# Moving the gates of a GRU step one gap later in a fused GRU and RK4 kernel

## The chip, the cores and the metric

One NeuronCore of a Trainium2 chip runs the whole kernel. The metric is the device time of one execution in microseconds, as the median over runs. TensorE, the matrix engine, is called PE in the profile; VectorE is DVE, ScalarE is ACT, GpSimd is POOL, and SP issues the transfers.

## The reference

Two recurrences run one after the other over 64 time steps, for a batch of 64 and a width of 512. The input `x` has the shape [64, 64, 512]; the state starts from `cond`.

The first recurrence is a GRU cell:

```
gi = x_t @ W_ih + b_ih          gh = h @ W_hh + b_hh
r = sigmoid(i_r + h_r)          z = sigmoid(i_z + h_z)
n = tanh(i_n + r * h_n)         h = (1 - z) * n + z * h
x1_t = x_t + h
```

The second is a Runge-Kutta step of fourth order of an oscillator network, driven by `x1_t`, with four stages per time step. Each stage needs one product with the 512 x 512 coupling matrix:

```
dq = q - q**3/3 - p + drive + tanh(q) @ coupling.T + bias
dp = 0.08 * (q + 0.7 - 0.8 * p)
out_t = x1_t + q after the four stages, with q and p clipped to +-20
```

The GRU does not depend on the oscillator, so the cell of step t+1 can be computed while the oscillator does step t.

## The kernel before

Everything lies transposed: the 512 units are 4 blocks (K = 4) of 128 partitions, and the batch of 64 is the free dimension, so a state is a tile of 128 x 256. To keep float32 accuracy with 16-bit matmuls, each factor is split into a high and a low part of 16 bits (`th_hi`, `th_lo`, `h_hi`, `h_lo`, and so on), and each product is three products: high by low weights, high by high, low by high. A coupling product is thus 48 matmuls of 64 columns, and it needs `th_lo` only for its last 16. The recurrent gates of a step are 96 matmuls for r and z (`gates_rz`, the last 32 of them need `h_lo`) and 48 for n (`gates_n`). The input projection `gi` is done for 4 steps at a time: 12 pieces of 12 matmuls of 256 columns for each group of 4 steps, three pieces (36 matmuls) in each step from 1 to 58.

A time step is four stages. In stage s, PE makes coupling product s; DVE reads it from PSUM in `stage_q(t, s)` and makes the next q; ACT makes `tanh`, then `tanh_hi` (the high half) and then `square`; PE can then start the next product. Between the end of product s and the start of product s+1 there is a gap, which PE fills with work of the GRU. Before the change the gaps hold:

- behind product 0: 18 matmuls of the projection
- behind product 1: the other 18
- behind product 2: the first 72 of the 96 matmuls of `gates_rz(t + 2)`
- behind product 3: the last 24, and the 48 of `gates_n(t + 2)`

The cell of step t+1 is spread over the other engines in step t. ACT does `gate_rz` in stage 0 and `gate_n` and `gate_z` in stage 1. DVE does `cell_n_rh` in stage 0 (L747) and `cell_n_in` at the start of stage 1 (L753). POOL then runs a chain of additions and products: `cell_d`, `cell_z`, `cell_h`, `cell_x1` and `cell_drive` (L1154 to L1177); the last one waits for `h_lo_ready` (L1204). `drive` is what the next time step's oscillator is driven by: DVE needs it in `start_e(t + 1)` (L1013), which stands just ahead of `stage_q(t, 3)`. ACT splits the new h in stage 2 and DVE makes `h_lo` just ahead of `stage_q(t, 2)`.

Each engine works its instructions strictly in the order of its program (`step` at L501, L684, L1069 and L1192), and waits on semaphores where it needs another engine's result. Nothing but this order and these waits decides when something runs. `size_x(t + 14)`, `split_x_hi` and `split_x_lo` prepare the input of later steps; `size_x` runs up to step 49, `split_x` up to step 54, the projection up to step 58.

In the profile L741 is the helper `fma`, L744 is `tt`, L345 all products of 64 columns and L399 the projection. Of the rows of L741, `q<-ps_rk` and `q_raw<-ps_rk` are `stage_q`, `h_lo<-h` is `split_h_lo`, `n_in<-ps_own` is `cell_n_in`, `q_sum<-q,q_step` is `end_q_sum` and `e_raw<-b_state,drive` is `start_e`. L750 is `cell_n_rh`, L826 `size_x`, L988 `clip_q`. L616, L620 and L624 are `tanh`, `tanh_hi` and `square`. On POOL, `h_minus_n<-h,n_gate` is `cell_d`, `ring<-ring,h` is `cell_x1`, `drive<-ring,rk_bias` is `cell_drive`, and `xs_lo<-xs_scaled,xs_hi` is `split_x_lo`.

Of the kernel before, what the change touches and what calls it, by code (L numbers as in the profile page):

```python
# [31 lines left out]
CHUNK = 4  # L32
# [5 lines left out]
SIZES_AHEAD = 14  # L38
# [3 lines left out]
def gru_rk4_kernel(nc, x_in, cond_in, wih_in, whh_in, cpl_in, bih_in, bhh_in, bias_in, out):  # L42
# [4 lines left out]
    K = 4  # L47
# [10 lines left out]
    with ctx:  # L58
# [275 lines left out]
        def _(pe):  # L334
# [164 lines left out]
            pe.wait_ge(cpl_lo_ready, K)  # L499

            def step(t):  # L501
                more_gates = t + 2 < T
                more_pieces = projects(t)
                first = first_piece(t)
                coupling(t, 0)
                if t == 0:
                    gates_rz(1, 64)
                    gates_n(1)
                    pe.wait_ge(xs_hi_ready, 2 * CHUNK)
                    pe.wait_ge(xs_lo_ready, 2 * CHUNK)  # L510
                    project(M3, 0, 2 * 3 * K)
                if more_pieces:
                    pe.wait_ge(xs_hi_ready, CHUNK * ((first + 2) // M3 + 1))
                    pe.wait_ge(xs_lo_ready, CHUNK * ((first + 2) // M3 + 1))
                    project(first, 0, 18)
                coupling(t, 1)
                if t == 0:
                    project(M3 + 2, 0, 4 * 3 * K)
                if more_pieces:
                    project(first, 18, 36)  # L520
                coupling(t, 2)
                if more_gates:
                    gates_rz(t + 2, 0, 72)
                coupling(t, 3)
                if more_gates:
                    gates_rz(t + 2, 72)
                    gates_n(t + 2)
            for t in range(T):
                step(t)

# [1 line left out]
        def _(act):  # L532
# [151 lines left out]
            def step(t):  # L684
                more_cells = t + 1 < T
                more_gates = t + 2 < T
                more_pieces = projects(t)
                first = first_piece(t)
                if t > 0:
                    tanh(t, 0)  # L690
                    tanh_hi(t, 0)
                    square(t, 0)
                if more_cells:
                    gate_rz(t + 1)
                if more_gates:
                    seed_rz(t + 2)
                tanh(t, 1)
                tanh_hi(t, 1)
                square(t, 1)
                if more_cells:  # L700
                    gate_n(t + 1)
                    gate_z(t + 1)
                if more_pieces:
                    store_gi(first)
                if t == 0:
                    store_gi(M3)
                    store_gi(M3 + 1)
                if more_gates:
                    seed_n(t + 2)
                if t == 0:  # L710
                    store_gi(M3 + 2)
                    store_gi(M3 + 3)
                tanh(t, 2)
                tanh_hi(t, 2)
                square(t, 2)
                if more_cells:
                    split_h_hi(t + 1)
                for u in splits_x(t):
                    split_x_hi(u)
                if t == 0:  # L720
                    store_gi(M3 + 4)
                if more_pieces:
                    store_gi(first + 1)
                tanh(t, 3)
                tanh_hi(t, 3)
                square(t, 3)
                if t == 0:
                    store_gi(M3 + 5)
                if more_pieces:
# [9 lines left out]
        def _(dve):  # L739
# [7 lines left out]
            def cell_n_rh(u):  # L747
                dve.wait_ge(n_summed, u + 1)
                dve.wait_ge(rz_ready, u + 1)
                nc.vector.scalar_tensor_tensor(out=part, in0=rz[:, 0:KB], scalar=1.0, in1=ps_n[:, 0:KB],  # L750
                                               op0=ALU.add, op1=ALU.mult).then_inc(n_rh_ready, 1)

# [28 lines left out]
            def stage_cube(t, s):  # L781

                dve.wait_ge(sq_ready, 4 * t + s + 1)
                if s == 1:
# [284 lines left out]
            def step(t):  # L1069
# [5 lines left out]
                if t > 0:  # L1075
                    split_tanh_lo(t, 0)
                    stage_cube(t, 0)

                if more_cells and t > 0:
                    cell_n_rh(t + 1)  # L1080
                stage_b(t, 0)
                stage_q(t, 0)

                if t == 0:
                    stage_y(0, 1)
                    seed_e(0, 2)
                    for u in range(2 * CHUNK, SIZES_AHEAD):
                        size_x(u)
                    cell_n_rh(1)
                if more_cells:  # L1090
                    cell_n_in(t + 1)
                if t > 0:
                    stage_y(t, 1)
                    seed_e(t, 2)
# [4 lines left out]
                stage_b(t, 1)  # L1099
                stage_q(t, 1)  # L1100

                c = sizes_chunk(t)
                stage_y(t, 2)
                if c is not None:

                    scale_x(c, 0)
                seed_e(t, 3)
                split_tanh_lo(t, 2)
                stage_cube(t, 2)
                if c is not None:  # L1110
                    scale_x(c, 1)
                sum_b(t, 2)
                stage_base(t, 2)
                if c is not None:
                    scale_x(c, 2)
                if more_cells:
# [7 lines left out]
                if t + SIZES_AHEAD < T:  # L1124
# [6 lines left out]
                    start_e(t + 1)  # L1131
                stage_q(t, 3)
                clip_q(t)
            for t in range(T):
                step(t)

        @block.gpsimd
        def _(pool):
# [53 lines left out]
            def step(t):  # L1192
                more_cells = t + 1 < T
                if t >= 1:
                    pool.wait_ge(y_ready, 3 * t + 1)
                    add_out(t - 1)
                step_q(t)
                if more_cells:
                    cell_d(t + 1)
                    cell_z(t + 1)  # L1200
                    cell_h(t + 1)
                    cell_x1(t + 1)
                if more_cells:
# [41 lines left out]
```

## Time and profile before

| | |
|---|---|
| median of 3 runs | 943.44 us (941.43 to 944.72) |
| span of the profiled execution | 941.9 us |
| PE busy | 900.1 us, 96% |
| DVE busy | 885.6 us, 94% |
| ACT busy | 681.2 us, 72% |
| POOL busy | 363.1 us, 39% |
| chain that ended last | PE 88%, DVE 6%, waiting of no visible cause 3%, ACT 2% |

The span of the profiled execution lies within the times of the runs, 1.5 us under their median. From about 60 to 870 us PE is busy all the time; before that lies the preparation of the weights, and after it five steps in which no projection is left to do. DVE is nearly as full as PE.

### The profile page before, as it was taken

The numbers are of one execution on the slowest core, as the hardware profiler recorded it, in microseconds if no ns is written. First come the engines' busy times: TensorE is split into PE (matmuls) and PEld (weight loads), VectorE is DVE, ScalarE is ACT, GpSimd is POOL, SyncE is SP. The second block draws the span as 40 slices with busy tenths as digits, with TensorE's granted clock in tenths as the row PEclk, the third lists the DMA queues.
The fourth block names the chain that finished last, engine by engine and source line by source line (L and its number), as shares of the span: only waits on it lengthen the run. The fifth ranks groups of instructions, "written<-read, shape, count | busy, mean of one in ns | idle before, by whom it ended". The sixth has DMA issues, their size and how long they took to land.

```text
span 941.9 us, 55551 instructions
## 1 busy us (share of the span) xinstructions
PE 900.1 (96%) x23917; PEld 863.1 (92%) x23917; DVE 885.6 (94%) x2376; ACT 681.2 (72%) x1670; POOL 363.1 (39%) x505
## 2 busy tenths in 40 slices
PE   5899999999999999999999999999999999999774
PEld 2689999999999999999999999999999999999764
DVE  7989999999999999999999999999999999999996
ACT  3958777777777777777777777777777777777552
POOL 0014444434434443443444344344434434433331
PEclk9999999999999999999999999999999999999997
DMA  9201111011011101101110110111000000000000
GB/s 345 70 25 32 44 31 37 26 38 32 25 38 32 37 26 37 32 26 38 32 34 29 37 32 26 37 32 32 26 20 22 26 24 17 27 26 20 21 14 13
DMA packets 29332, 35.81 MB, mean 38 GB/s; under 512 B 3616, under 2 KB 27936, under 8 KB 28960
## 3 DMA queue, kind: packets, MB, share of 16 engines
q1 hardware_dynamic: 29088, 32.27, 10.7%
q8 instruction: 188, 3.08, 1.4%
q14 instruction: 56, 0.46, 0.2%
HBM read 23.87 MB, written 8.39 MB: 34 GB/s over the span
## 4 chain that ended last, share of the span: by engine, by line
PE 88%; DVE 6%; issue 3%; ACT 2%; DMA 1%; SPq 0%; POOLq 0%; POOL 0%; DVEq 0%; ACTq 0%
PE ps_rk L345 36%; PE ps_gi L399 25%; PE ps_rz L345 18%; PE ps_n L345 9%; PE ps_gi L408 1%; DVE wih_lo L741 1%; DMA gi<-wih_in 1%; DVE q L741 1%; DVE ps_own L787 0%; DVE ps_own L744 0%; DVE whh_lo L741 0%; ACT ps_act L616 0%; ACT th_hi L620 0%; DVE ps_own L741 0%; ACT gi L559 0%
## 5 line engine op out<-in xcount | busy, mean ns | idle before, releaser
L616 ACT ACTIVATE ps_act<-q 128x256 f32<-128x256 f32 x256 | 98.9, 386 | 160.4 <-DVE q L741 159.0
L399 PE MATMUL ps_gi<-xs_hi,wih_hi 128*128 128x256 f16 x720 | 196.3, 273 | 0.3 <-ACT gi L559 0.3
L399 PE MATMUL ps_gi<-xs_lo,wih_hi 128*128 128x256 f16 x720 | 196.3, 273 | 0.0
L399 PE MATMUL ps_gi<-xs_hi,wih_lo 128*128 128x256 f16 x720 | 196.2, 273 | 0.0
L345 PE MATMUL ps_rk<-th_hi,cpl_lo 128*128 128x64 f16 x4096 | 162.1, 193 | 22.7 <-ACT th_hi L620 20.0
L345 PEld LDWEIGHTS ps_rk<-th_hi,cpl_lo 128*128 128x128 f16 x4096 | 144.7, 98 | 26.7 <-issue 23.1
L345 PE MATMUL ps_rk<-th_lo,cpl_hi 128*128 128x64 f16 x4096 | 162.7, 194 | 0.0
L345 PE MATMUL ps_rk<-th_hi,cpl_hi 128*128 128x64 f16 x4096 | 162.3, 193 | 0.0
L345 PEld LDWEIGHTS ps_rk<-th_lo,cpl_hi 128*128 128x128 f16 x4096 | 138.2, 98 | 0.1
L345 PEld LDWEIGHTS ps_rk<-th_hi,cpl_hi 128*128 128x128 f16 x4096 | 138.0, 98 | 0.0
L1142 POOL TENSOR_TENSOR ring<-ring,q 128x256 f32<-128x256 f32 x64 | 46.7, 729 | 217.2 <-DVE ps_own L744 206.7
L741 DVE SCALAR_TENSOR_TENSOR th_lo<-ps_act,th_hi 128x256 f16<-128x256 f32 x256 | 108.2, 423 | 23.0 <-ACT ps_act L624 22.6
L620 ACT ACTIVATE th_hi<-ps_act 128x256 f16<-128x256 f32 x256 | 98.1, 383 | 8.2
L1145 POOL TENSOR_TENSOR q_step<-q 128x256 f32<-128x256 f32 x64 | 46.6, 728 | 148.9 <-DVE q L741 148.9
L559 ACT ACTIVATE gi<-ps_gi,gi_bias,gi_unscale 128x256 f32<-128x256 f32 x184 | 101.5, 553 | 2.9 <-PE ps_gi L399 1.6
L741 DVE SCALAR_TENSOR_TENSOR ps_rk<-ps_own,minus_y,e 128x256 f32<-128x256 f32 x192 | 94.7, 493 | 6.3
L624 ACT ACTIVATE ps_act<-q 128x256 f32<-128x256 f32 x256 | 98.0, 383 | 0.0
L1142 POOL TENSOR_TENSOR drive<-ring,rk_bias 128x256 f32<-128x256 f32 x63 | 38.6, 612 | 111.3 <-DVE h_lo L741 111.3
L787 DVE SCALAR_TENSOR_TENSOR ps_own<-ps_act,q 128x256 f32<-128x256 f32 x192 | 81.1, 422 | 0.0
L345 PE MATMUL ps_rz<-h_lo,whh_hi 128*128 128x64 f16 x2016 | 79.3, 193 | 0.0
L399 PEld LDWEIGHTS ps_gi<-xs_hi,wih_lo 128*128 128x128 f16 x720 | 70.5, 98 | 8.2
L399 PEld LDWEIGHTS ps_gi<-xs_hi,wih_hi 128*128 128x128 f16 x720 | 70.5, 98 | 7.3 <-ACT gi L559 0.4
(174 smaller groups left out, 2059.6 us busy)
## 6 DMA issues: line engine op xcount, KB each, us to landing
ring<-x_in SPq DMA_DIRECT2D x64, 128.0 KB, 2.3
out<-ring SPq DMA_DIRECT2D x64, 128.0 KB, 1.7
xs_raw<-x_in SPq DMA_DIRECT2D x60, 128.0 KB, 2.3
gi<-wih_in SPq DMA_DIRECT2D x4, 768.0 KB, 7.9
whh_raw<-whh_in SPq DMA_DIRECT2D x4, 768.0 KB, 11.4
cpl_raw<-cpl_in SPq DMA_DIRECT2D x1, 1024.0 KB, 15.5
q<-cond_in SPq DMA_DIRECT2D x1, 128.0 KB, 2.0
h<-cond_in SPq DMA_DIRECT2D x1, 128.0 KB, 8.4
```

The lines of the kernel that those rows point to most:

```text
L345: mm = nc.tensor.matmul(ps[:, m * B:(m + 1) * B], w[:, k, w_cols + m * P:w_cols + (m + 1) * P], v[:, k * B:(k + 1) * B], start=False, stop ...
L399: last = nc.tensor.matmul(ps.rearrange("p (j b) -> p j b", j=CHUNK), w[:, k, m * P:(m + 1) * P], v[:, :, k, :], start=(r == 0), stop=(r == ...
L408: nc.tensor.matmul(ps, operand[:, 0:P], operand, start=True, stop=True)
L559: nc.scalar.activation(gi[g // M3 % 2][:, m, :, :].rearrange("p j b -> p (j b)"), piece_place(g), ACT.Identity, bias=gi_bias[:, m:m + 1], ...
L616: nc.scalar.activation(th, q[:, s, :], ACT.Tanh).then_inc(th_ready, 1)
L620: nc.scalar.activation(th_hi[:, :], th, ACT.Copy, scale=TANH_SCALE).then_inc(th_hi_ready, 1)
L624: nc.scalar.activation(sq, q[:, s, :], ACT.Square, scale=(STAGE_DT[s] / 3) ** 0.5).then_inc(sq_ready, 1)
L741: nc.vector.scalar_tensor_tensor(out=dst, in0=a, scalar=c, in1=b, op0=ALU.mult, op1=op1).then_inc(done, 1)
L787: nc.vector.scalar_tensor_tensor(out=cube[:, :] if s == 0 else part, in0=sq, scalar=-OWN[s], in1=q[:, s, :], op0=ALU.add, op1=ALU.mult).th ...
L1142: nc.gpsimd.tensor_tensor(dst, a, b, ALU.add).then_inc(done, 1)
L1145: nc.gpsimd.tensor_tensor(dst, a, b, ALU.subtract).then_inc(done, 1)
```

## The change

The work is the same, matmul for matmul and operation for operation. It is placed otherwise:

- PE: the last 24 matmuls of `gates_rz` and the 48 of `gates_n` for step t+1 now stand behind product 0 of step t (before: behind product 3 of step t-1). The projection stands behind products 1 and 2. The first 72 of `gates_rz(t + 2)` stand behind product 3.
- ACT: `gate_rz` and `seed_rz` move from stage 0 to stage 1; `gate_n`, `gate_z`, a store of the projection and `seed_n` from stage 1 to stage 2; `split_h_hi`, a store and `split_x_hi` from stage 2 to stage 3. The third store moves to stage 0 of the next step.
- DVE: `cell_n_rh` moves from stage 0 to the end of stage 1, `cell_n_in` from stage 1 to stage 2, `split_h_lo` from the end of stage 2 to behind `clip_q` of stage 3, and `size_x` from stage 3 to stage 0.
- POOL: the wait of `cell_drive` for `h_lo` is gone; `drive` follows at once behind `cell_x1`.

```diff
@@ PE, step(t)
                 coupling(t, 0)
+                if more_cells:
+                    gates_rz(t + 1, 64 if t == 0 else 72)
+                    gates_n(t + 1)
+                coupling(t, 1)
                 if t == 0:
-                    gates_rz(1, 64)
-                    gates_n(1)
...
-                    project(M3, 0, 2 * 3 * K)
+                    project(M3, 0, 3 * 3 * K)
                 if more_pieces:
...
                     project(first, 0, 18)
-                coupling(t, 1)
+                coupling(t, 2)
                 if t == 0:
-                    project(M3 + 2, 0, 4 * 3 * K)
+                    project(M3 + 3, 0, 3 * 3 * K)
                 if more_pieces:
                     project(first, 18, 36)
-                coupling(t, 2)
+                coupling(t, 3)
                 if more_gates:
                     gates_rz(t + 2, 0, 72)
-                coupling(t, 3)
-                if more_gates:
-                    gates_rz(t + 2, 72)
-                    gates_n(t + 2)
@@ ACT, step(t): order after square(t, 0)
+                store_gi(first_piece(t - 1) + 2)
+                tanh(t, 1); tanh_hi(t, 1); square(t, 1)
                 gate_rz(t + 1)
                 seed_rz(t + 2)
-                tanh(t, 1); tanh_hi(t, 1); square(t, 1)
+                tanh(t, 2); tanh_hi(t, 2); square(t, 2)
                 gate_n(t + 1)
                 gate_z(t + 1)
                 store_gi(first)
                 seed_n(t + 2)
-                tanh(t, 2); tanh_hi(t, 2); square(t, 2)
+                tanh(t, 3); tanh_hi(t, 3); square(t, 3)
                 split_h_hi(t + 1)
-                split_x_hi(u)
                 store_gi(first + 1)
-                tanh(t, 3); tanh_hi(t, 3); square(t, 3)
-                store_gi(first + 2)
+                split_x_hi(u)
                 keep_b(t + 1)
                 seed_e1(t + 1)
@@ DVE, step(t)
                     stage_cube(t, 0)
-                    cell_n_rh(t + 1)
+                    size_x(t + SIZES_AHEAD)
                 stage_b(t, 0)
                 stage_q(t, 0)
-                    cell_n_in(t + 1)
                 stage_y(t, 1)
...
                 stage_b(t, 1)
+                    cell_n_rh(t + 1)
                 stage_q(t, 1)
                 stage_y(t, 2)
+                    cell_n_in(t + 1)
                 seed_e(t, 3)
...
                 stage_base(t, 2)
-                    split_h_lo(t + 1)
                 stage_q(t, 2)
                 end_q_sum(t)
                 end_b(t)
-                    size_x(t + SIZES_AHEAD)
...
                     start_e(t + 1)
                 stage_q(t, 3)
                 clip_q(t)
+                    split_h_lo(t + 1)
@@ POOL, step(t)
                     cell_x1(t + 1)
-                if more_cells:
-                    pool.wait_ge(h_lo_ready, t + 3)
                     cell_drive(t + 1)
```

Two waits are changed beside this: `cell_n_rh` waits for `base_ready` of stage 1, since it now writes the scratch tile `part` behind it, and the wait of `stage_cube` for `n_in_ready` is at stage 2.

## Rows read from the trace of the kernel before

**Rows 1.** The page: busy us of each engine (share of the span).
```profile
PE 900.1 (96%) x23917; PEld 863.1 (92%) x23917; DVE 885.6 (94%) x2376; ACT 681.2 (72%) x1670; POOL 363.1 (39%) x505
```
**Rows 2.** The chain of waits, early and in the middle: start us, us, what.
```profile
59.36 5.41 PE ps_gi L399 x48
...
71.77 1.40 PE ps_rk L345 x48
...
443.65 1.40 PE ps_rk L345 x48
445.05 1.97 PE ps_gi L399 x18
...
451.78 2.10 PE ps_rz L345 x72
```
**Rows 3.** The page's costliest groups: busy us, mean ns | idle before.
```profile
L345 PE MATMUL ps_rk<-th_hi,cpl_hi 128*128 128x64 f16 x4096 | 162.3, 193 | 0.0
```
**Rows 4.** Busy time by stretch: us, PE, PEld, DVE, ACT, POOL, PEclk, DMA share, GB/s.
```profile
442.00:455.73 13.73, 13.73 (x379) 13.32 (x376) 13.15 (x36) 10.44 (x27) 5.80 (x8) 1.00 0.11 33
...
882.00:895.50 13.50, 10.19 (x343) 10.01 (x340) 12.74 (x34) 8.14 (x22) 4.97 (x7) 1.00 0.08 24
```
**Rows 5.** The timeline, 885 to 900 us: start us, us, instruction, [idle before].
```profile
886.66 0.42 DVE L741 SCALAR_TENSOR_TENSOR th_lo<-ps_act,th_hi 128x256 f16<-128x256 f32 x1
...
888.32 0.48 DVE L741 SCALAR_TENSOR_TENSOR q<-ps_rk,rk_unscale,base 128x256 f32<-128x256 f32 x1
...
889.78 0.63 PE L345 MATMUL ps_rk<-th_hi,cpl_lo 128*128 128x64 f16 x16 [1.80 <-ACT th_hi L620]
...
890.02 0.42 DVE L741 SCALAR_TENSOR_TENSOR th_lo<-ps_act,th_hi 128x256 f16<-128x256 f32 x1 [0.23 <-ACT ps_act L624]
...
891.36 0.48 DVE L741 SCALAR_TENSOR_TENSOR h_lo<-h,scale,h_hi 128x256 f16<-128x256 f32 x1
891.75 0.48 DVE L741 SCALAR_TENSOR_TENSOR q<-ps_rk,rk_unscale,base 128x256 f32<-128x256 f32 x1
...
894.65 0.42 DVE L741 SCALAR_TENSOR_TENSOR e_raw<-b_state,drive 128x256 f32<-128x256 f32 x1
894.99 0.48 DVE L741 SCALAR_TENSOR_TENSOR q_raw<-ps_rk,rk_unscale,base 128x256 f32<-128x256 f32 x1
895.50 0.29 DVE L988 TENSOR_SCALAR q<-q_raw 128x256 f32<-128x256 f32 x1
895.83 0.43 DVE L744 TENSOR_TENSOR ps_own<-q,b_state 128x256 f32<-128x256 f32 x1
...
897.09 0.42 DVE L741 SCALAR_TENSOR_TENSOR th_lo<-ps_act,th_hi 128x256 f16<-128x256 f32 x1
...
898.44 0.48 DVE L741 SCALAR_TENSOR_TENSOR q<-ps_rk,rk_unscale,cube 128x256 f32<-128x256 f32 x1
```
**Rows 6.** The timeline of one step in the middle.
```profile
445.09 0.48 DVE L741 SCALAR_TENSOR_TENSOR q<-ps_rk,rk_unscale,cube 128x256 f32<-128x256 f32 x1
...
447.09 0.73 POOL L1145 TENSOR_TENSOR h_minus_n<-h,n_gate 128x256 f32<-128x256 f32 x1 [0.72 <-ACT n_gate L589]
...
447.97 0.72 POOL L1162 TENSOR_TENSOR z_part<-z_gate,h_minus_n 128x256 f32<-128x256 f32 x1
...
449.65 0.73 POOL L1142 TENSOR_TENSOR ring<-ring,h 128x256 f32<-128x256 f32 x1
...
452.05 0.61 POOL L1142 TENSOR_TENSOR drive<-ring,rk_bias 128x256 f32<-128x256 f32 x1 [1.68 <-DVE h_lo L741]
...
452.28 0.66 DVE L741 SCALAR_TENSOR_TENSOR q_sum<-q,q_step 128x256 f32<-128x256 f32 x1
...
452.62 0.85 POOL L1145 TENSOR_TENSOR xs_lo<-xs_scaled,xs_hi 128x256 f16<-128x256 f32 x1
```
**Rows 7.** All instances of `q_sum`: duration ns min/median/max, first and last start us.
```profile
L741 DVE SCALAR_TENSOR_TENSOR q_sum<-q,q_step x64: 415/661/669, 66.6 to 935.1; 128x256 f32<-128x256 f32 x64
```
**Rows 8.** The timeline of PE near the end of the span.
```profile
925.79 1.04 PE L345 MATMUL ps_rk<-th_lo,cpl_hi 128*128 128x64 f16 x16
```

More of the change, by code:

```diff
@@ L501, in step @@
             def step(t):
+                more_cells = t + 1 < T
                 more_gates = t + 2 < T
@@ L692, in step @@
                     square(t, 0)
+                if t > 1 and projects(t - 1):
+                    store_gi(first_piece(t - 1) + 2)
+                if t == 1:
+                    store_gi(M3 + 5)
+                tanh(t, 1)
+                tanh_hi(t, 1)
+                square(t, 1)
                 if more_cells:
@@ L696, in step @@
                     seed_rz(t + 2)
-                tanh(t, 1)
-                tanh_hi(t, 1)
-                square(t, 1)
+                if t == 0:
+                    store_gi(M3)
+                    store_gi(M3 + 1)
+                tanh(t, 2)
+                tanh_hi(t, 2)
+                square(t, 2)
                 if more_cells:
@@ L705, in step @@
                 if t == 0:
-                    store_gi(M3)
-                    store_gi(M3 + 1)
+                    store_gi(M3 + 2)
+                    store_gi(M3 + 3)
                 if more_gates:
                     seed_n(t + 2)
[L710 to L715, printed above, removed]
+                tanh(t, 3)
+                tanh_hi(t, 3)
+                square(t, 3)
                 if more_cells:
                     split_h_hi(t + 1)
-                for u in splits_x(t):
-                    split_x_hi(u)
                 if t == 0:
@@ L723, in step @@
                     store_gi(first + 1)
[L724 to L729, printed above, removed]
-                    store_gi(first + 2)
+                for u in splits_x(t):
+                    split_x_hi(u)
                 if more_cells:
@@ L749, in cell_n_rh @@
                 dve.wait_ge(rz_ready, u + 1)
+                if u > 0:
+                    dve.wait_ge(base_ready, 3 * u - 2)
                 nc.vector.scalar_tensor_tensor(out=part, in0=rz[:, 0:KB], scalar=1.0, in1=ps_n[:, 0:KB],
@@ L783, in stage_cube @@
                 dve.wait_ge(sq_ready, 4 * t + s + 1)
-                if s == 1:
+                if s == 2:
                     dve.wait_ge(n_in_ready, min(t + 2, T))
@@ L1077, in step @@
                     stage_cube(t, 0)
-                if more_cells and t > 0:
-                    cell_n_rh(t + 1)
+                if 0 < t < T - SIZES_AHEAD:
+                    size_x(t + SIZES_AHEAD)
                 stage_b(t, 0)
@@ L1084, in step @@
                 if t == 0:
-                    stage_y(0, 1)
-                    seed_e(0, 2)
-                    for u in range(2 * CHUNK, SIZES_AHEAD):
+                    for u in range(2 * CHUNK, SIZES_AHEAD + 1):
                         size_x(u)
-                    cell_n_rh(1)
-                if more_cells:
-                    cell_n_in(t + 1)
-                if t > 0:
-                    stage_y(t, 1)
-                    seed_e(t, 2)
+                stage_y(t, 1)
+                seed_e(t, 2)
                 split_tanh_lo(t, 1)
@@ L1099, in step @@
                 stage_b(t, 1)
+                if more_cells:
+                    cell_n_rh(t + 1)
                 stage_q(t, 1)
@@ L1106, in step @@
                     scale_x(c, 0)
+                if more_cells:
+                    cell_n_in(t + 1)
                 seed_e(t, 3)
                 split_tanh_lo(t, 2)
-                stage_cube(t, 2)
                 if c is not None:
                     scale_x(c, 1)
+                stage_cube(t, 2)
                 sum_b(t, 2)
-                stage_base(t, 2)
                 if c is not None:
                     scale_x(c, 2)
-                if more_cells:
-                    split_h_lo(t + 1)
+                stage_base(t, 2)
                 stage_q(t, 2)
@@ L1123, in step @@
                     scale_x(c, 3)
-                if t + SIZES_AHEAD < T:
-                    size_x(t + SIZES_AHEAD)
                 split_tanh_lo(t, 3)
@@ L1133, in step @@
                 clip_q(t)
+                if more_cells:
+                    split_h_lo(t + 1)
             for t in range(T):
@@ L1202, in step @@
                     cell_x1(t + 1)
-                if more_cells:
-                    pool.wait_ge(h_lo_ready, t + 3)
                     cell_drive(t + 1)
```

## The prediction

> **What bounds the kernel now.** I read the page first: PE is busy for 96% of the span and DVE for 94% [rows 1], so both can be the bound, and shares alone don't say which. The chain of waits decides it for the long middle part. From 59 us to 870 us it holds nothing but PE pieces that follow each other without a break, and one step is four products of 1.40 us, two projection parts of 1.97 us and two parts of gates of 2.10 us (72 matmuls each), 5.60 + 3.94 + 4.20 = 13.74 us [rows 2]. The table by stretch shows the same step as 13.73 us, all of it PE, with 13.15 us of DVE [rows 4]. Behind the projection, from 871 us on, a step takes 13.50 us although PE works only 10.19 us of it [rows 4]: there the chain runs over DVE and ACT. So there are two loops of nearly one length. PE needs 13.73 us, and the loop over DVE and ACT 13.50. The 0.23 us between them is all the cover there is for a step in the middle.
>
> The placement matters because the two loops meet four times in a step. Let Q1 to Q4 be the DVE operations that read products 0 to 3 (Q4 is `q_raw`). The last timeline in the tail shows the DVE side free of PE's queue [rows 5]: Q4 to Q1 is 3.45 us (894.99 to 898.44), Q2 to Q3 is 3.43, Q3 to Q4 is 3.24 (891.75 to 894.99), which leaves 3.38 of the 13.50 for Q1 to Q2. PE needs, for the same four, a gap and a product each.
>
> **The change, part by part.** No operation is added or dropped, so the busy sums stay. What changes is the length between each pair of Qs.
>
> PE: the gaps are now 2.10, 1.97, 1.97 and 2.10 us behind products 0 to 3, so PE asks 3.50 us for Q4 to Q1, 3.50 for Q1 to Q2, 3.37 and 3.37. The sum is still 13.74.
>
> DVE, Q4 to Q1: `cell_n_rh` leaves and `size_x` comes. Operations that don't depend on each other start about 0.08 us less than their own duration apart, so both cost 0.33 us and cancel. `h_lo` is put between the clip and `y`. Clip to `y` was 0.33 (895.50 to 895.83). Now the clip takes 0.20 (0.29 - 0.08) and `h_lo` 0.39 (891.36 to 891.75) [rows 5], which is 0.26 more. Of this 0.05 is given back, because `th_lo` waited that long for ACT's square (by the spacing before it). So 3.45 + 0.21 = 3.66.
>
> DVE, Q1 to Q2: Q to `th_lo` is held by ACT at 1.70 us (888.32 to 890.02, idle before it 0.23 for `square`), so the departure of `n_in` from here gives nothing. From `th_lo` to Q it was 1.66 (886.66 to 888.32) [rows 5], and `cell_n_rh` adds 0.33. That is 3.69.
>
> DVE, Q2 to Q3: 1.70, then 1.73 less the 0.39 of `h_lo` [rows 5], 3.04. `n_in` fills the idle time ahead of `th_lo`. But here PE has its say: the product starts 1.46 us after the Q that feeds it (888.32 to 889.78) [rows 5], takes 1.40 [rows 2], its last matmul ends 0.16 behind its slot (193 ns [rows 3] against 1.40/48 = 29 ns), and DVE starts 0.04 later. So 3.06.
>
> Q3 to Q4: 3.24 for DVE, 3.37 for PE (1.97 + 1.40). Without POOL that makes Q4 = Q2 + 6.43, and the loop 3.66 + 3.69 + 6.43 = 13.78 us. DVE is late in two stages, and cannot bring back what PE, which goes on at its own pace in the next two, doesn't wait to give. This is the lower bound of the loop: 0.05 over PE's 13.73.
>
> POOL: this is the part that I think decides. Before, `cell_d` starts 2.00 us after the Q whose stage has `gate_n` (445.09 to 447.09) and `cell_x1` 4.56 us after it (449.65), and then POOL sits 1.68 us until `h_lo` lets `drive` go [rows 6]. `drive` had almost a full stage to spare ahead of `start_e`. Now `gate_n` is in stage 2, and all of this counts from Q2. `cell_x1` ends at Q2 + 5.29, `drive` starts 0.15 later (a dependent POOL operation starts 0.88 after one of 0.73: 447.09 to 447.97 [rows 6]) and ends at Q2 + 6.05. `start_e` can start about 0.08 later and Q4 0.34 behind it (894.65 to 894.99 [rows 5]): Q2 + 6.47, against 6.43 that PE allows. Even undisturbed, `drive` is just late.
>
> It won't be undisturbed. `q_sum` takes 0.66 us with `drive` running and 0.415 where POOL is idle [rows 6, 7]; it ends 0.28 after `drive` does (452.66 to 452.94). So a DVE operation with two SBUF inputs and POOL hold each other up, one whole operation at a time. The Trainium skill, in "SBUF — State Buffer", section "Who interferes with whom", says the same of such an operation against a GpSimd instruction that reads SBUF, and the trace agrees with its 0.66 us. It adds that a `tensor_scalar` in a two-port mode takes the same pair, which would touch the two clips as well; no row here shows that.
>
> In the new order `q_sum` starts at Q2 + 3.46 (3.06 + 0.40), inside `cell_z` (2.88 to 3.60). DVE doesn't suffer, since it waits for `th_lo` anyway, but `cell_h` is pushed back by some 0.07 (`q_sum` ends at 3.88; `cell_h` would have started at 3.68, and part of the delay hides in its start). The clip of b at Q2 + 5.43 lies just ahead of `drive` and may cost 0.08. I take both: `drive` ends at 6.20, `start_e` starts at 6.28, Q4 at 6.62. The unknown here is bounded by 6.43 (drive in time) and 7.07 (POOL's `xs_lo` gets in ahead of `start_e`, see the rivals). 6.62 is nearest to the rows.
>
> The loop is then 3.66 + 3.69 + 6.62 = 13.97 us, 0.24 over PE's. PE shows it as idle time ahead of products 0 and 2, waiting for ACT's `th_hi`.
>
> **The sum.** Steps 3 to 49 have everything: 47 x 0.24 = +11.3 us. In steps 1 and 2 two inputs are split, now in the stage in which ACT also has `keep_b`, `seed_e1` and `scale_e1`: one more pair of ACT operations, about 0.8 us, of which I let 0.65 come through, +1.3. From step 50 on `size_x` is gone from Q4 to Q1: 13.97 - 0.33 = 13.64, under PE's 13.73 to step 58, so 0. In the four steps behind the projection 13.64 stands against 13.50: +0.6. At the start, the projection of 5.41 us between products 1 and 2 of step 0 [rows 2] is split over two gaps, gates of 2.1 us are put off into step 1, and ACT's stores are what `tanh` waits for; followed through, product 0 of step 1 starts 0.3 us earlier than 71.77 [rows 2]. Bounds: +-2. At the end, a third of a product takes 1.04 us at 925.79 [rows 8] against 0.63 at 889.78 [rows 5], so PE runs slowly there. The gates of the last step now lie one gap later and may move or shorten that stretch; I count 0, with bounds of -2.2 and +1.
>
> In total 11.3 + 1.3 + 0.6 - 0.3 = +12.9 us. On the profiled execution that is 941.9 + 12.9 = 954.8; it lies 1.5 us under the median of the runs, so the median goes to 943.4 + 12.9 = 956.3, say 956.
>
> **Rivals.**
> (a) PE's cover holds: not slower. The place is the same two stages. If the new neighbours on DVE cost only 0.05 us less than I add (they are sums of eight or nine spacings), and `drive` is there by Q2 + 6.0, the loop is 13.73 and PE stays without a gap. For it: the 1.68 us that POOL idled [rows 6] shows that the old chain waited for order, not for work; DVE's stages are more even in count. Against it: `drive` cannot beat 6.05 by its own rows. Price: the start's -0.3 and what the end gives, 943, or 941 with the whole -2.2 of the clock.
> (b) Only DVE's unevenness counts, `drive` arrives in time because Q3 is later than I think: 13.78, so 47 x 0.05 + 0.6 + 1.3 - 0.3 = +4, 947.
> (c) `xs_lo` gets in first. It follows `drive` on POOL with a spacing of 0.57 (452.05 to 452.62 [rows 6]). If its inputs are ready by then, it starts at 6.20, ends at about 6.87, and `start_e` ends 0.28 later, as `q_sum` did: Q4 = 7.07, loop 14.42, 47 x 0.69 = +32, 976. Against it: ACT now makes `xs_scaled` behind a store, and I put its end at Q2 + 6.33, too late to get ahead. The Trainium skill's page named above says that issue order decides who blocks; by that rule all hangs on this 0.1 us.
>
> **How the numbers follow.** The forecast has 0.56, (b) 0.14, (c) 0.07, (a) 0.23 with its two forms (0.17 for 943, 0.06 for 941). The forecast's own range is 949 to 964 (Q4 between 6.50 and 6.78). Since cases of no change hold almost a quarter, the range for 8 in 10 reaches from 943 to 969; (c) stays out. About 0.3%, 2.8 us, is what can be told from no change: faster 0.06, same 0.19, slower 0.75.
>
> **What would show it.** In the changed profile: PE idle ahead of `ps_rk` products for `th_hi`, some 0.2 us a step, from step 3 to 49, none from 50 to 58; steps of 13.9 to 14.0 us; DVE's `e_raw` waiting for POOL's `drive`, and POOL without its wait for `h_lo`; Q1 to Q2 at 3.69 and Q4 to Q1 at 3.66; `q_sum` still at 0.6 us or more. If the chain is PE alone with steps of 13.73 us, I am wrong. If `e_raw` never waits but steps are longer, then (b) holds and the POOL part is wrong. If `e_raw` takes 0.66 or more and steps are 14.4 us, it is (c).

## The result, and the profile after

The changed kernel takes 972.01 us (median of 6 runs, 968.68 to 973.96) against 942.43 us (940.41 to 946.47) for the kernel before in the same comparison. The ratio is 1.0314, with a 95% interval of 1.0295 to 1.0333: slower by 29.6 us, where 12.9 had been forecast. In the profiled executions the span went from 941.9 to 969.1 us, +27.2. The other 2.4 us lie within the scatter between executions, which goes with the granted clock: of the six runs of the changed kernel, two at a mean clock of 1.000 have spans of 966.9 and 967.3 us, and three at 0.991 to 0.993 have 971.4 to 972.2.

The page of the changed kernel shows the busy sums and the chain that ended last:

```profile
PE 914.6 (94%) x23917; PEld 865.6 (89%) x23917; DVE 893.5 (92%) x2376; ACT 668.8 (69%) x1670; POOL 373.5 (39%) x505
...
DVE 50%; issue 22%; ACT 16%; PE 10%; DMA 1%; DVEq 1%; POOL 0%; SPq 0%; POOLq 0%; ACTq 0%
```

Against [rows 1] the number of instructions is the same on each engine. The sums tell little more; the chain tells more. Before, PE held 88% of it, a row of pieces without a break [rows 2]. Now PE holds 10% of it, DVE 50% and ACT 16%. PE's waits for `th_hi` after the change (us in total, times, longest); before there were 12 of them with 20.0 us, at the start and behind the projection:

```profile
PE ps_rk L345 <- ACT th_hi L619: 28.8, 56, 2.5
```

One step of the middle, the step that stands opposite [rows 6], in the timeline (start us, us, engine, line, instruction, [idle before]). The line numbers differ a little from before: `fma` is L740, `tt` L743, `clip_b` L1045, POOL's sums L1138:

```profile
442.74 0.48 DVE L740 SCALAR_TENSOR_TENSOR q<-ps_rk,rk_unscale,cube 128x256 f32<-128x256 f32 x1
...
446.44 0.48 DVE L740 SCALAR_TENSOR_TENSOR q<-ps_rk,rk_unscale,base 128x256 f32<-128x256 f32 x1
...
449.14 0.41 DVE L743 TENSOR_TENSOR base<-q,ps_own 128x256 f32<-128x256 f32 x1
...
449.67 0.48 DVE L740 SCALAR_TENSOR_TENSOR q<-ps_rk,rk_unscale,base 128x256 f32<-128x256 f32 x1
450.07 0.42 DVE L740 SCALAR_TENSOR_TENSOR q_sum<-q,q_step 128x256 f32<-128x256 f32 x1
450.12 0.95 POOL L1138 TENSOR_TENSOR h<-z_part,n_gate 128x256 f32<-128x256 f32 x1
...
452.02 0.61 POOL L1138 TENSOR_TENSOR drive<-ring,rk_bias 128x256 f32<-128x256 f32 x1
452.04 0.74 DVE L1045 TENSOR_SCALAR b_state<-b_raw 128x256 f32<-128x256 f32 x1
452.70 0.41 DVE L740 SCALAR_TENSOR_TENSOR base<-q_sum,ps_own 128x256 f32<-128x256 f32 x1
453.04 0.41 DVE L740 SCALAR_TENSOR_TENSOR e_raw<-b_state,drive 128x256 f32<-128x256 f32 x1
...
453.37 0.47 DVE L740 SCALAR_TENSOR_TENSOR q_raw<-ps_rk,rk_unscale,base 128x256 f32<-128x256 f32 x1
...
457.00 0.48 DVE L740 SCALAR_TENSOR_TENSOR q<-ps_rk,rk_unscale,cube 128x256 f32<-128x256 f32 x1
```

Four distances and one duration matter here. Q1 to Q2 is 3.70 us, Q2 to Q3 3.23, Q3 to Q4 3.70, Q4 to Q1 3.63: a step of 14.26 us. The duration is that of `clip_b` (`b_state<-b_raw`), 0.74 us. It starts 0.02 us after `drive` on POOL and ends 0.15 us after `drive` does; alone it takes 0.28. All instances of that clip, first after and then before the change (ns min/median/max):

```profile
L1045 DVE TENSOR_SCALAR b_state<-b_raw x64: 275/735/745, 66.9 to 964.2; 128x256 f32<-128x256 f32 x64
```

```profile
L1044 DVE TENSOR_SCALAR b_state<-b_raw x64: 276/283/285, 68.6 to 937.1; 128x256 f32<-128x256 f32 x64
```

The steps behind step 50 got longer too, which had not been expected. The table by stretch, which answers to [rows 4] (us; busy of PE, PEld, DVE, ACT, POOL; PEclk, DMA share, GB/s), and the timeline of one such step:

```profile
850.00:864.09 14.09, 13.90 (x379) 13.40 (x375) 12.95 (x36) 9.53 (x25) 5.20 (x8) 1.00 0.08 22
```

```profile
849.94 0.61 POOL L1138 TENSOR_TENSOR drive<-ring,rk_bias 128x256 f32<-128x256 f32 x1
849.97 0.73 DVE L1045 TENSOR_SCALAR b_state<-b_raw 128x256 f32<-128x256 f32 x1
...
851.29 0.47 DVE L740 SCALAR_TENSOR_TENSOR q_raw<-ps_rk,rk_unscale,base 128x256 f32<-128x256 f32 x1
...
853.14 0.63 PE L345 MATMUL ps_rk<-th_hi,cpl_lo 128*128 128x64 f16 x16 [0.19 <-ACT th_hi L619]
...
854.75 0.48 DVE L740 SCALAR_TENSOR_TENSOR q<-ps_rk,rk_unscale,cube 128x256 f32<-128x256 f32 x1
```

Where the 27.2 us are, taken from the starts of the 64 `clip_q` in both traces (both profiled executions have a lowered clock in the last step, 0.73 and 0.77): before the first one -1.4, in steps 1 and 2 +1.1, in the 48 steps from there to step 50 +22.9 (0.48 a step), in the next eight +3.0, in the four behind the projection +2.0, in the last one -0.5.

### The profile page after: what moved, and what is told of

The parts are those of the page before. It is cut to its first block, busy times and chain, and to the rows that moved or that the text cites. A ratio compares the mean times of both kernels' runs of the same rounds, so it can differ in the third digit from the quotient of the medians.

```text
span 969.1 us, 55488 instructions
## 1 busy us (share of the span) xinstructions
PE 914.6 (94%) x23917; PEld 865.6 (89%) x23917; DVE 893.5 (92%) x2376; ACT 668.8 (69%) x1670; POOL 373.5 (39%) x505
## 4 chain that ended last, share of the span: by engine, by line
DVE 50%; issue 22%; ACT 16%; PE 10%; DMA 1%; DVEq 1%; POOL 0%; SPq 0%; POOLq 0%; ACTq 0%
DVE q L740 8%; DVE ps_own L788 7%; PE ps_rk L345 5%; DVE ps_own L740 5%; ACT ps_act L615 5%; ACT th_hi L619 5%; ACT ps_act L623 3%; DVE b_state L1045 3%; DVE n_in L740 3%; DVE th_lo L740 3%; PE ps_gi L399 2%; DVE b_sum L740 2%; DVE base L743 2%; DVE ps_own L743 2%; DVE q_raw L740 2%
## 5 line engine op out<-in xcount | busy, mean ns | idle before, releaser
L1141 POOL TENSOR_TENSOR h_minus_n<-h,n_gate 128x256 f32<-128x256 f32 x63 | 46.2, 733 | 282.6 <-ACT n_gate L588 282.6
L740 DVE SCALAR_TENSOR_TENSOR th_lo<-ps_act,th_hi 128x256 f16<-128x256 f32 x256 | 107.9, 422 | 43.3 <-ACT ps_act L623 43.2
L740 DVE SCALAR_TENSOR_TENSOR ps_rk<-ps_own,minus_y,e 128x256 f32<-128x256 f32 x192 | 94.0, 490 | 4.5
L1138 POOL TENSOR_TENSOR ring<-ring,q 128x256 f32<-128x256 f32 x64 | 46.6, 727 | 86.8 <-DVE ps_own L743 76.5
## 6 DMA issues: line engine op xcount, KB each, us to landing
whh_raw<-whh_in SPq DMA_DIRECT2D x4, 768.0 KB, 11.3
cpl_raw<-cpl_in SPq DMA_DIRECT2D x1, 1024.0 KB, 15.3
```

The source lines that it names most:

```text
L740: nc.vector.scalar_tensor_tensor(out=dst, in0=a, scalar=c, in1=b, op0=ALU.mult, op1=op1).then_inc(done, 1)
L1138: nc.gpsimd.tensor_tensor(dst, a, b, ALU.add).then_inc(done, 1)
L1141: nc.gpsimd.tensor_tensor(dst, a, b, ALU.subtract).then_inc(done, 1)
```

## Theories, and the experiments

The first theory: the clip of b is held up by POOL's `drive`, which costs 0.46 us (0.74 less 0.28) between Q3 and Q4 in about three steps of four. (So the program's order and its waits don't alone decide when something runs, as the section on the kernel before has it: these hold-ups do too.) The first rival: the clip only fills time that `e_raw` would wait for `drive` anyway. The runs below take the clip out of `drive`'s way in several ways, and then try to give back the rest of the loss. Every ratio is to the kernel before, run on the same chip.

**The clip reads PSUM.** `b_raw` lies in a PSUM tile and not in SBUF, all else as in the changed kernel:

```diff
-        b_raw = sb("b_raw", [P, KB])
+        b_raw = y_b
```

> The changed kernel, with b_raw written to PSUM (in place of y_b) instead of SBUF, so that the clip of b no longer reads SBUF. Theory A (the clip of b, 0.74 us instead of 0.28, is held up by POOL's drive and that lengthens Q3 to Q4 from 3.24 to 3.70): the clip takes about 0.41 us in every step and is never held up; Q2 to Q4 falls from 6.93 to about 6.6, where drive (ready at Q2 + 6.2) becomes the next thing that is waited for; steps fall from 14.26 to about 13.95 us, the whole to about 957 us. Rival B (my forecast: drive is late anyway, the clip only hides behind it): e_raw waits for drive, steps stay at 14.2 or more, 968 to 972 us.

Measured: 960.13 us, ratio 1.0187 (1.0155 to 1.0219), span 957.7. The ordinary steps are 13.99 us, those behind step 50 13.76 to 13.84. The group of all clips, and the same place in the timeline:

```profile
L1045 DVE TENSOR_SCALAR b_state<-ps_own x64: 406/415/416, 68.3 to 952.7; 128x256 f32<-128x256 f32 x64
```

```profile
449.44 0.61 POOL L1138 TENSOR_TENSOR drive<-ring,rk_bias 128x256 f32<-128x256 f32 x1
449.46 0.41 DVE L1045 TENSOR_SCALAR b_state<-ps_own 128x256 f32<-128x256 f32 x1
449.79 0.41 DVE L740 SCALAR_TENSOR_TENSOR base<-q_sum,ps_own 128x256 f32<-128x256 f32 x1
```

`drive` starts 0.02 us ahead of the clip, as in the changed kernel, and this time nothing is held up: the next operation starts 0.33 us behind the clip and not 0.66. A clip from PSUM is slower by itself (0.41 against 0.28), and still the step is 0.27 us shorter. So what the clip reads makes the hold-up: with its input in PSUM the same start beside `drive` costs nothing. `e_raw` doesn't wait for `drive` in the ordinary step, as had been expected; DVE's own operations set Q4 here.

**The clip stands ahead of `th_lo`.** Only its place is another:

```diff
+                clip_b(t)
                 split_tanh_lo(t, 3)
                 stage_cube(t, 3)
-                clip_b(t)
```

> The changed kernel, with the clip of b moved ahead of th_lo of stage 3, into the 0.56 us in which DVE idles there. Theory A: the clip meets at most the end of POOL's h, its cost is hidden in the idle time, and Q2 to Q4 falls to 6.6 (bounded by drive) or, if drive isn't late at all, to 6.43 (bounded by PE). Steps of 13.95 or 13.78 us; 957 or 950 us. If e_raw is seen to wait for drive, the forecast's second step (drive late by about 0.2) was right and only covered by the clip. Rival B: no gain, 968 to 972.

Measured: 958.53 us, 1.0168 (1.0144 to 1.0193), span 955.7; ordinary steps 13.99 us.

```profile
446.58 0.37 DVE L1045 TENSOR_SCALAR b_state<-b_raw 128x256 f32<-128x256 f32 x1
...
447.76 0.62 POOL L1138 TENSOR_TENSOR drive<-ring,rk_bias 128x256 f32<-128x256 f32 x1
447.90 0.42 DVE L740 SCALAR_TENSOR_TENSOR base<-q_sum,ps_own 128x256 f32<-128x256 f32 x1
448.41 0.42 DVE L740 SCALAR_TENSOR_TENSOR e_raw<-b_state,drive 128x256 f32<-128x256 f32 x1
448.75 0.48 DVE L740 SCALAR_TENSOR_TENSOR q_raw<-ps_rk,rk_unscale,base 128x256 f32<-128x256 f32 x1
```

This is the step that the prediction described, but for Q3, which still comes 0.17 us later than forecast. Q2 stands at 442.17. `drive` ends at Q2 + 6.21, `e_raw` starts as soon as it may, at Q2 + 6.24, 0.51 us behind `base`, and Q4 stands at Q2 + 6.58 (forecast 6.20, 6.28 and 6.62). The span falls by 13.4 us (969.1 - 955.7). By stretches that is 7.7 us in the 48 steps, 2.4 in the next eight, 1.4 in the four behind the projection, 1.7 in the last step and 0.2 ahead of the first. The last step is not the clip's doing (us; busy of PE, PEld, DVE, ACT, POOL; PEclk, DMA share, GB/s), first in the changed kernel and then here:

```profile
950.47:965.42 14.95, 8.19 (x192) 7.75 (x192) 11.85 (x31) 4.60 (x14) 1.45 (x2) 0.77 0.03 10
```

```profile
938.83:952.10 13.27, 6.25 (x192) 5.88 (x192) 11.94 (x32) 4.59 (x14) 1.46 (x2) 1.00 0.04 12
```

In the changed kernel the granted clock falls to the lower of its two levels (1.2 GHz) for part of that step; PE had been busy for 8.1 of 14.0 us just before (938 to 952 us). In all six kernels here whose profile has the clock at 1.00 in the last step, it takes 13.3 to 13.4 us, with the clip held up or not; in those where it falls, 14.6 to 16.5. So the clip costs 11.4 of the 27.2 us. The version that reads PSUM gives 11.2 over the same stretches. The rival holds for a small part: with the clip gone `e_raw` waits for `drive`, and so the 0.46 give back 0.35 only (6.93 - 6.58).

**`size_x` back in stage 3.** It leaves Q4 to Q1:

```diff
-                if 0 < t < T - SIZES_AHEAD:
-                    size_x(t + SIZES_AHEAD)
                 stage_b(t, 0)
...
+                if 0 < t < T - SIZES_AHEAD:
+                    size_x(t + SIZES_AHEAD)
                 split_tanh_lo(t, 3)
```

> The changed kernel, with size_x back in stage 3, ahead of th_lo, where DVE idles 0.56 us. Theory A (size_x lies on the path Q4 to Q1, which without it is bounded at 3.46 by ACT's seed, scale and tanh and by PE): steps fall from 14.26 to 14.09, as in steps 50 and later, 47 x 0.17 = 8 us, about 963 us. Rival C (size_x costs its full 0.33 there, as the forecast had it): steps of 13.93, 954 us. Rival D (the excess is POOL alone): no change.

Measured: 966.22 us, 1.0254 (1.0227 to 1.0281), span 963.9; ordinary steps 14.10 us (14.09 expected), steps with `scale_x` 14.25, the clip still at 0.74 in the ordinary ones. The step loses 0.16 us and not the 0.33 that `size_x` takes on DVE, and 14.10 is also what steps 51 to 58 take, which have no `size_x` anyway. The late step above shows why: Q4 to Q1 is 3.46 us there, and PE itself waits for ACT's `th_hi` at 853.14. Without `size_x` it is no longer DVE but the way over ACT and PE that sets this distance.

**`size_x` between `base` and Q3.** Same edit as the last, but the call stands between `stage_base(t, 2)` and `stage_q(t, 2)`.

> The changed kernel, with size_x between base and stage_q of stage 2, where h_lo stood before. Theory A (base to q is 0.53 us because q reads base; an independent operation between them costs only about 0.13): Q2 to Q3 grows from 3.23 to about 3.36, Q4 to Q1 falls from 3.64 to 3.46, steps 14.21, total about 969 to 970 us, and base to q is then 0.67 us with size_x in it. Rival (no bubble, DVE was simply late): size_x adds its 0.33, steps 14.4 us, 979 us.

Measured: 960.78 us, 1.0195 (1.0167 to 1.0223), span 960.9; ordinary steps 13.95 us, much less than the 14.21 expected.

```profile
445.20 0.41 DVE L743 TENSOR_TENSOR base<-q,ps_own 128x256 f32<-128x256 f32 x1
445.53 0.42 DVE L827 TENSOR_REDUCE x_sizes<-xs_raw 128x1 bf16<-128x256 f32 x1
445.86 0.48 DVE L740 SCALAR_TENSOR_TENSOR q<-ps_rk,rk_unscale,base 128x256 f32<-128x256 f32 x1
...
446.18 0.73 POOL L1138 TENSOR_TENSOR h<-z_part,n_gate 128x256 f32<-128x256 f32 x1
446.25 0.94 DVE L740 SCALAR_TENSOR_TENSOR q_sum<-q,q_step 128x256 f32<-128x256 f32 x1
...
447.86 0.61 POOL L1138 TENSOR_TENSOR drive<-ring,rk_bias 128x256 f32<-128x256 f32 x1
...
448.23 0.40 DVE L1045 TENSOR_SCALAR b_state<-b_raw 128x256 f32<-128x256 f32 x1
```

A whole `size_x` between the two makes `base` to Q3 0.66 us, where it was 0.53 with nothing between (449.14 to 449.67 in the changed kernel). PE isn't what Q3 waited for, as its product had ended 0.21 us earlier. So 0.53 is the distance of these two DVE operations, of which the second reads what the first made, against 0.33 between neighbours that don't: 0.20 us that another operation can fill. The expectation failed at another place. Q3 came 0.13 us later, and that turned an order round: `h` on POOL now starts 0.07 us ahead of `q_sum`, where it had started 0.05 us after it. Now `q_sum` pays (0.94 us), in a stretch where DVE waits for ACT anyway, and POOL does not: `drive` comes 0.22 us earlier after Q2 (442.50; 5.36 against 5.58), and the clip meets only its end. A tenth of a microsecond decides which engine pays, and by that how much the step does.

**The clip early and `size_x` in stage 3, together.** The edits of the second and third experiment.

> The changed kernel with both moves: the clip of b ahead of th_lo of stage 3, and size_x back in stage 3. Theory A (loop = Q4 to Q1 3.46 by ACT and PE, Q1 to Q2 3.70 by DVE, Q2 to Q4 6.58 by POOL's drive): steps of 13.75 to 13.8 us, about 950 us; e_raw still waits for drive. Rival (Q2 to Q4 isn't bounded by drive but by DVE's count): size_x in stage 3 lengthens Q3 to Q4 again and steps stay at 13.95 or more, 957 us.

Measured: 961.4 us, 1.0212 (1.0194 to 1.0231), span 958.3: a miss. The ordinary steps did fall to 13.84 and 13.75 us, but the twelve steps that also make a scale for the projection (`scale_x`, every fourth step) are 14.9 us, where each of the two moves by itself had left them at 14.3. One of them, from Q3 on:

```profile
432.55 0.73 POOL L1138 TENSOR_TENSOR h<-z_part,n_gate 128x256 f32<-128x256 f32 x1
432.62 0.94 DVE L740 SCALAR_TENSOR_TENSOR q_sum<-q,q_step 128x256 f32<-128x256 f32 x1
...
433.81 0.36 DVE L817 TENSOR_TENSOR gi_unscale<-x_pow,wih_pow 128x1 f32<-128x1 f32 x1
...
434.23 0.61 POOL L1138 TENSOR_TENSOR drive<-ring,rk_bias 128x256 f32<-128x256 f32 x1
434.42 0.57 DVE L1045 TENSOR_SCALAR b_state<-b_raw 128x256 f32<-128x256 f32 x1
434.91 0.41 DVE L740 SCALAR_TENSOR_TENSOR th_lo<-ps_act,th_hi 128x256 f16<-128x256 f32 x1
...
435.38 0.64 PE L345 MATMUL ps_rk<-th_lo,cpl_hi 128*128 128x64 f16 x16 [0.40 <-DVE th_lo L740]
435.63 0.67 POOL L1141 TENSOR_TENSOR xs_lo<-xs_scaled,xs_hi 128x256 f16<-128x256 f32 x1 [0.79 <-ACT xs_scaled L550]
...
436.04 0.55 DVE L740 SCALAR_TENSOR_TENSOR e_raw<-b_state,drive 128x256 f32<-128x256 f32 x1
436.50 0.47 DVE L740 SCALAR_TENSOR_TENSOR q_raw<-ps_rk,rk_unscale,base 128x256 f32<-128x256 f32 x1
```

Three operations are held up by three of POOL's: `q_sum` (0.94) by `h`, the clip (0.57) by `drive`, `e_raw` (0.55) by `xs_lo`. With `size_x` among them there is no idle time left to swallow it, `th_lo` is late, and PE itself waits 0.40 us for it. Q3 to Q4 is 4.28 us.

**`drive` before x1.** On top of the last one, POOL adds the input and the bias ahead of time, so that `drive` follows directly on `h`; the sum that had stood between comes behind it.

```diff
-                add(drive[:, :].rearrange("p (k b) -> p k b", b=B), ring[:, u % SLOTS, :].rearrange("p (k b) -> p k b", b=B),
-                    rk_bias[:, :].unsqueeze(2).broadcast_to([P, K, B]), drive_ready)
+                add(drive[:, :], x_biased[:, :], h[:, :], drive_ready)
```

> As the one with both moves, and drive is made one POOL operation earlier: x + bias is added in POOL's idle time ahead of the cell, drive = that sum + h comes directly behind h, and x1 = x + h behind drive. Theory A (drive is the last bound over PE's 13.73): Q2 to Q4 falls to 6.43, the DVE, ACT and POOL side to about 13.6 us, PE is without gaps again, steps of 13.73 and 13.80 us, 940 to 944 us, level with the kernel before. Rival (another cost of the later cell remains, such as the uneven stages or ACT's load in stage 3): steps of 13.8 or more, 948 us.

Measured: 963.13 us, 1.0235 (1.0212 to 1.0259), span 961.3: the second miss. The ordinary steps are 13.84, no shorter than without it. `e_raw` no longer waits for `drive` and Q3 to Q4 falls from 3.35 to 3.29 us, but Q4 to Q1 rises from 3.55 to 3.61. The 3.0 us more in the span are those of the last step, at a lowered clock in this profile (16.31 against 13.27 us). The steps with `scale_x` stay at 14.95, with `q_sum` at 0.95 and the clip at 0.56.

**The clip from PSUM and `size_x` in stage 3.** To tell whether the clip makes those steps long.

> The changed kernel with b_raw in PSUM (the clip of b can't be held up) and size_x back in stage 3 at its old place. Theory A (all collisions with POOL that DVE can't hide are gone but that of xs_lo with the clip of q): Q4 to Q1 3.5, Q1 to Q2 3.70, Q2 to Q3 3.23, Q3 to Q4 3.37 to 3.40; ordinary steps 13.8 us, steps with scale_x 14.1 to 14.3 (q_sum still waits for POOL's h there, 0.94 us, but the clip no longer 0.57), about 949 us. Rival (the long steps with scale_x, 14.9 us in the kernel with the early clip, come from size_x in stage 3 alone): they stay at 14.8, 958 us.

Measured: 962.6 us, 1.0215 (1.0191 to 1.0239), where theory A had about 949 and the rival 958. The clip takes 0.41 everywhere, and the long steps are still 14.87 us: `e_raw` starts at 436.62, 0.10 us behind POOL's `xs_lo`, and takes 0.85. So it isn't the hold-up of the clip. It isn't `size_x` in stage 3 alone either, as the rival had it: the run with only that move has steps of 14.25 us. The same place there:

```profile
437.91 0.41 DVE L740 SCALAR_TENSOR_TENSOR e_raw<-b_state,drive 128x256 f32<-128x256 f32 x1
437.93 0.92 POOL L1141 TENSOR_TENSOR xs_lo<-xs_scaled,xs_hi 128x256 f16<-128x256 f32 x1 [0.79 <-ACT xs_scaled L550]
```

There the clip, not held up in this step, leaves room for the next operation after 0.20 us and not 0.33, `e_raw` starts 0.02 us ahead of `xs_lo`, and POOL pays. It takes both, `size_x` in this stage and a clip that costs 0.13 us more, to let `xs_lo` get ahead of `e_raw`.

**All three together.**

> As the one before, and drive one POOL operation earlier. Theory A: drive is in time by 0.8 us in every step, so ordinary steps fall only from 13.8 to 13.75, where PE and th_lo of stage 0 bound them; with POOL's x1 now where drive was, e_raw (two SBUF inputs) can meet it: between 945 and 950 us. If it is under 940 it beats both kernels; I give that 1 in 20. Rival (drive was still a bound): 940 to 944 us.

Measured: 962.45 us, 1.0221 (1.0199 to 1.0243), the same steps again, 13.83 and 14.87: another miss, as 945 to 950 had been expected. No version that keeps the new order came near the kernel before, and the lowest median among them is that of the clip moved alone, with an interval that overlaps that of the clip from PSUM.

**`drive` waits for the clip.** The changed kernel with one wait more on POOL, so that the order is turned:

```diff
+                    pool.wait_ge(b_ready, t + 1)
                     cell_drive(t + 1)
```

> The changed kernel, with POOL's drive waiting for the clip of b (b_ready), so that the clip is first in every step. Theory A (start_e needs both one after the other, so the order doesn't matter): the clip is back at 0.28 us, but drive ends 0.35 to 0.4 later and e_raw waits for it; Q2 to Q4 stays at 6.9 to 7.0, steps 14.2 to 14.3, 968 to 974 us. Rival B2 (only the held-up clip costs): steps of 13.95, 957 us.

Measured: 984.01 us, 1.045 (1.0432 to 1.0469). The ordinary steps are 14.30 us, as expected: the clip is back at 0.28, and what it gains `e_raw` loses in waiting for `drive`. The whole is 10 us above the 968 to 974 expected, since the steps with `scale_x` are 15.02 where the changed kernel has 14.06, and there rival (c) of the prediction is seen at work:

```profile
444.37 0.28 DVE L1045 TENSOR_SCALAR b_state<-b_raw 128x256 f32<-128x256 f32 x1
...
444.72 0.61 POOL L1138 TENSOR_TENSOR drive<-ring,rk_bias 128x256 f32<-128x256 f32 x1 [0.96 <-DVE b_state L1045]
445.29 0.67 POOL L1141 TENSOR_TENSOR xs_lo<-xs_scaled,xs_hi 128x256 f16<-128x256 f32 x1
445.37 0.88 DVE L740 SCALAR_TENSOR_TENSOR e_raw<-b_state,drive 128x256 f32<-128x256 f32 x1 [0.40 <-POOL drive L1138]
```

**The kernel before, without POOL's wait.** The 1.68 us for which POOL waited for `h_lo` [rows 6] looked like waste. Here the wait is taken out of the kernel before, and nothing else:

```diff
                 if more_cells:
-                    pool.wait_ge(h_lo_ready, t + 3)
                     cell_drive(t + 1)
```

> The kernel before with one line less: POOL's drive doesn't wait for h_lo, so that it follows x1 at once, in stage 2 and not at the start of stage 3. Theory A (what hurts in the changed kernel is where drive falls against the clip of b, not that it runs without the wait): no change, 942 us, PE without gaps; q_sum, which met drive, is back at 0.41 us, and the clip stays at 0.28. Rival (the wait was what kept POOL out of DVE's way): other DVE operations are held up and steps grow beyond 13.73, 945 us or more.

Measured: 951.87 us, 1.0114 (1.0093 to 1.0135), span 948.8: slower, and the rival won. All instances of `h_lo` (478 ns in the median before), and the place:

```profile
L741 DVE SCALAR_TENSOR_TENSOR h_lo<-h,scale,h_hi x65: 470/876/884, 30.8 to 926.3; 128x256 f16<-128x256 f32 x65
```

```profile
440.76 0.67 POOL L1145 TENSOR_TENSOR xs_lo<-xs_scaled,xs_hi 128x256 f16<-128x256 f32 x1 [0.35 <-ACT xs_scaled L551]
440.84 0.88 DVE L741 SCALAR_TENSOR_TENSOR h_lo<-h,scale,h_hi 128x256 f16<-128x256 f32 x1
```

`q_sum` falls back from 0.66 [rows 7] to 0.41, since `drive` is gone from there. But `xs_lo` now runs 0.08 us ahead of `h_lo`, just before Q3, and holds it up by 0.40. The steps become 13.90 us up to step 54, the last with an `xs_lo`, and are 13.73 from there on. The wait had kept POOL in a place where only `q_sum` paid, ahead of idle time. The change drops this wait too.

## Why the prediction was wrong

The direction was right, and the main mechanism too. PE does lose its cover, the loop over DVE and ACT sets the step, and the ends of `drive` and Q4 are close to those of the prediction once the clip is out of the way. The size was less than half. Point by point:

- Q1 to Q2, forecast 3.69: measured 3.70. Q4 to Q1, forecast 3.66: 3.63. Both held. PE idles ahead of product 0 for `th_hi` by 0.19 us in most steps. It does so in steps 51 to 58 too (853.14 above), where the forecast had none.
- The clip of b, **the step that failed**. It was priced as 0.08 us on `drive`, with the clip first. In fact `drive` started first, by 0.02 us, and DVE paid 0.46 for one instruction. With this Q2 to Q4 is 6.93 and not 6.62. `drive` itself ended at Q2 + 6.19, and 6.20 had been forecast, but that is luck in its parts: `q_sum` held POOL's `h` up by 0.22 us (0.95 for 0.73) and not by 0.07, the clip cost `drive` nothing and not 0.08, and where `h` isn't held up `drive` ends at 5.98 and not at 6.05. The hold-up of the clip is 11.4 of the 14.3 us by which the forecast missed the span (27.2 less 12.9). The prediction had the rule in its hands. The Trainium skill, "SBUF — State Buffer", section "Who interferes with whom", says that a `tensor_scalar` in a two-port mode takes the pair of ports that DVE shares with GpSimd, and that whichever of the two issues first keeps the other out for its whole instruction. By that rule the clip behind `drive` costs up to a whole `drive`, and the trace agrees, with 0.74 us for 0.28. The prediction let it go as shown by no row, and took 0.08 instead of giving it its own rival. Worked out from its rows, that rival has `drive` ending at Q2 + 6.12, the clip 0.15 later, Q4 at about 6.86, and 47 x 0.48, some 23 us (an estimate).
- Q2 to Q3, forecast 3.06: measured 3.23. The spacing of `base` to Q was carried over from the profile as 0.33, but there `h_lo` had stood between them and hidden that one reads the other. With `h_lo` gone it is 0.53. In the ordinary step of the changed kernel the delay costs little by itself, since Q4 then hangs on the end of `drive`, which counts from Q2. But it decided who was first. The clip starts 2.37 us after Q3 in the prediction and in the trace (449.67 to 452.04). From a Q3 at 3.06 it would have started at Q2 + 5.43, ahead of `drive` at 5.58; from 3.23 it starts at 5.60, behind it. What a clip ahead by 0.15 would have cost `drive` no run shows; with `drive` made to wait for the clip the steps were 14.30 us. The same holds at `q_sum`: the run with `size_x` between `base` and Q3 shows that 0.13 us more puts `h` ahead.
- Steps 50 to 58, forecast 13.73, and the four behind them, forecast 13.64: measured about 14.1 for all twelve. Without `size_x` Q4 to Q1 falls to 3.46 us and not to 3.33, and the clip is held up in every one of them (0.73). With the clip moved they are 13.73 to 13.84. Forecast for both stretches +0.6 us, measured +5.0, of which 3.8 were the clip.
- The steps with `scale_x` were not priced apart. In the changed kernel they take 14.06 us, only 0.17 more than the 13.90 before: Q3 comes 0.12 us later there, `h` starts ahead of `q_sum`, which takes 0.93 us, `drive` ends at Q2 + 5.97, and the clip isn't held up. With the clip moved they take 14.3 us, since `q_sum` is held up all the same. With it moved the 48 steps are 15.3 us over those before, where 11.3 had been forecast; besides these steps there are single ones of up to 14.5 us, whose cause stays open.
- Steps 1 and 2: forecast +1.3, measured +1.1. The start -0.3 against -1.4, well inside its bounds of 2; first `clip_q` stood between 68.1 and 70.2 us in kernels whose start is the same code, and no run here tells what makes that difference. The end: -0.5 against 0, both profiles having a lowered clock in that step; its bounds of -2.2 and +1 are what the clock makes of it here (13.3 to 16.5 us over all kernels, 15.47 in that before).
- `e_raw` waiting for `drive` was named as what would show the forecast right, and "if `e_raw` never waits but steps are longer, (b) holds". In the changed kernel it waits in one step of 64 (0.17 us), for the clip stands in front and has been held up already. That sign would have led to the wrong rival. The wait is seen where the clip is moved ahead of `th_lo`, and where `drive` is made to wait for the clip.

Of the rivals, (c) named the right mechanism, an exclusive hold-up behind a POOL operation, but at the wrong pair of instructions. It was kept at 0.07 and left outside the range; the measured 972 lies next to its 976.

What stays open: why the first `clip_q` differs by up to 2 us between such kernels, what makes the single longer steps, and whether some order of POOL's chain keeps all eight of its operations away from two-input DVE operations with the gates in their new place. Those tried here (the clip early, `drive` early, a wait more) are not all.

## What to carry to other kernels

Where DVE and POOL share a loop, write down for each POOL operation which DVE operations could start beside it, and price the one behind it at nearly the full remaining time of the one ahead, not at a few hundredths: a plan that hangs on which of two engines is 0.1 us ahead has two prices, and both belong into the range. A wait that looks idle may be what keeps two engines apart, so look at what the released operation will run beside before taking it out. And a spacing read between two operations holds only for the neighbours that it was read with: when the one between them leaves, the dependence shows.

## What the runs showed of the hardware

- A `tensor_scalar` of 128x256 float32 from SBUF to SBUF, 0.28 us alone, took 0.74 when a POOL addition of 0.61 had started 0.02 us earlier. In the steps shown, the operation held up ends after the other by its own time less 0.13 to 0.19 us: the clip by 0.15 (0.28 alone), `q_sum` by 0.28 (0.42), `h_lo` by 0.29 (0.48), POOL's `h` by 0.58 (0.73). From PSUM to SBUF it took 0.41, with and without that neighbour, in all 64 steps (406 to 416 ns). The Trainium skill, in the same section, says that a DVE instruction with at most one input in SBUF and outside those modes doesn't contend; this trace agrees.
- The hold-up works both ways, and in these cases whichever started second paid: `h` on POOL 0.95 us for 0.73 where `q_sum` began 0.05 us earlier, `q_sum` 0.94 for 0.42 where `h` began 0.07 us earlier.
- Even a tiny operation pays: `gi_unscale`, 128x1, took 0.36 us beside POOL in the long steps, and 0.14 at the least.
- Two DVE operations of 128x256 that don't depend on each other stand 0.33 us apart (0.41 each); `base` and the `q` that reads it stand 0.53 apart, with PE's product ready before.
- The granted clock fell to the lower level in the last step of six of the twelve profiles, and that step took 14.6 to 16.5 us there against 13.3 to 13.4 at the full clock.
